# Halving the columns of the first tile's modulation weights ahead of layer 1

**Trace summary.** The page is one execution under the profiler, slowest core; times in us unless marked ns, Lnnn a source line. Parts: engine busy times, 40 slices in busy tenths (PEclk is TensorE's granted clock), DMA queues, the critical chain, the costliest instruction groups (busy, mean ns, idle before and its releaser), DMA issues.

```text
span 259.7 us, 2992 instructions; the slowest of 8 cores (254.5 to 259.7 us)
## 1 busy us (share of the span) xinstructions
PE 246.2 (95%) x1159; PEld 195.1 (75%) x1159; DVE 131.4 (51%) x241; ACT 85.7 (33%) x146; POOL 64.9 (25%) x64
## 2 busy tenths in 40 slices
PE   5969999999959999999999999999999999999992
PEld 4727788448748888887789777788888888888892
DVE  6877332428992942296227612323899255326231
ACT  3116777330001144451118934053400115340000
POOL 5213889302020050009007973060020000000000
PEclk9999998899997988999999999999999999999999
DMA  6999999889000366000040260211000003000111
GB/s 150 293 346 311 261 363 262 268 205 297 29 0 3 162 187 228 3 0 0 11 150 1 103 222 3 82 45 46 3 0 0 0 3 163 0 0 3 73 51 48
DMA packets 11924, 28.39 MB, mean 109 GB/s; under 512 B 1108, under 2 KB 2404, under 8 KB 10880
## 3 DMA queue, kind: packets, MB, share of 16 engines
q1 hardware_dynamic: 11216, 26.81, 32.5%
q0 software_dynamic: 512, 1.12, 1.9%
q10 hardware_dynamic: 176, 0.21, 0.3%
HBM read 22.82 MB, written 5.83 MB: 110 GB/s over the span
## 4 chain that ended last, share of the span: by engine, by line
PE 79%; DMA 8%; DVE 8%; POOL 2%; issue 1%; SPq 1%; ACT 0%; DVEq 0%; ACTq 0%
PE ps_h L940 12%; PE ps_h L942 12%; PE ps_h L941 12%; PE ps_o L948 9%; PE ps_o L950 9%; PE ps_o L949 9%; DMA early<-in_L_cond_ffada_w 4%; DMA x_sb<-in_x 4%; PE ps_o L1023 2%; PE ps_x L914 2%; PE ps_o L1024 2%; PE ps_o L1025 2%; DVE stats L555 2%; PE ps_h L1011 1%; PE ps_h L1013 1%
## 5 line engine op out<-in xcount | busy, mean ns | idle before, releaser
L588 DVE TENSOR_TENSOR h_lo<-whole,h_hi 128x512 fp32r<-128x512 f32 (+1 forms) x40 | 27.3, 682 | 63.8 <-ACT h_hi L445 63.7
L940 PE MATMUL ps_h<-y_hi,w_hi 128*128 128x512 f32 x128 | 51.5, 402 | 0.0
L942 PE MATMUL ps_h<-y_hi,w_lo 128*128 128x512 f32 x128 | 51.3, 401 | 0.0
L941 PE MATMUL ps_h<-y_lo,w_hi 128*128 128x512 f32 x128 | 51.3, 400 | 0.0
L948 PE MATMUL ps_o<-w_hi,h_hi 128*128 128x512 f32 (+1 forms) x128 | 51.2, 400 | 0.0
L950 PE MATMUL ps_o<-w_hi,h_lo 128*128 128x512 f32 (+1 forms) x128 | 49.6, 387 | 0.0
L949 PE MATMUL ps_o<-w_lo,h_hi 128*128 128x512 f32 (+1 forms) x128 | 49.5, 387 | 0.0
L444 ACT ACTIVATE whole<-ps_h,b_all 128x512 f32<-128x512 f32 (+1 forms) x40 | 26.1, 653 | 63.6 <-PE ps_h L942 55.5
L940 PEld LDWEIGHTS ps_h<-y_hi,w_hi 128*128 128x128 f32 x128 | 25.0, 196 | 5.4
L942 PEld LDWEIGHTS ps_h<-y_hi,w_lo 128*128 128x128 f32 x128 | 25.0, 195 | 5.2
L941 PEld LDWEIGHTS ps_h<-y_lo,w_hi 128*128 128x128 f32 x128 | 25.0, 196 | 5.1
(11 more groups left out here) (139 smaller groups left out, 300.4 us busy)
## 6 DMA issues: line engine op xcount, KB each, us to landing
raw<-in_L_cond_ff_w SPq DMA_DIRECT2D x3, 1024.0 KB, 14.4
x_sb<-in_x SPq DMA_DIRECT2D x3, 1024.0 KB, 7.3
out<-x_sb SPq DMA_DIRECT2D x3, 1024.0 KB, 4.1
early<-in_L_cond_ffada_w SPq DMA_DIRECT2D x4, 512.0 KB, 11.1
raw<-in_L_cond_ada_w SPq DMA_DIRECT2D x2, 1024.0 KB, 11.0
raw<-in_L_cond_ssm_w SPq DMA_DIRECT2D x2, 1024.0 KB, 10.1
raw<-in_L_cond_bwd_w SPq DMA_DIRECT2D x2, 1024.0 KB, 9.0
x_sb<-in_x SPq DMA_DIRECT2D x2, 512.0 KB, 6.2
```

The source lines that it names most:

```text
L588: nc.vector.tensor_tensor(h_lo[:, m, 0:width], whole[:, m % 2, 0:width], h_hi[:, m, 0:width].bitcast(F32), ALU.subtract).then_inc(pipe.h_l ...
L940: nc.tensor.matmul(to, cut_hi, hi, start=(k == 0), stop=False)
L941: nc.tensor.matmul(to, cut_hi, lo, start=False, stop=False)
L942: last = nc.tensor.matmul(to, cut_lo, hi, start=False, stop=(k == K - 1))
```

**Starting point.**

| | us |
|---|---|
| time, median of 3 runs | 259.24 (258.98 to 260.58) |
| profiled execution, its own time | 261.48 |
| its span, slowest core (spans of all cores) | 259.7 (254.5 to 259.7) |
| TensorE busy | 246.2 (95%) |
| VectorE busy | 131.4 (51%) |
| ScalarE busy | 85.7 (33%) |

**Computes.**

```python
def _L0_cond_ref(x, t, mask, ...):
    m = mask[:, :, None]
    emb = jax.nn.silu(t) @ ada_w + ada_b
    shift, scale, gate_msa = jnp.split(emb, 3, axis=1)
    norm = _layernorm(x) * (1.0 + scale[:, None]) + shift[:, None]
    norm = jnp.where(m, norm, 0.0)
    fwd = _ssm_fallback(norm, ssm_w1, ssm_b1, ssm_w2, ssm_b2)
    bwd = flip(_ssm_fallback(flip(norm), bwd_w1, bwd_b1, bwd_w2, bwd_b2))
    x = x + gate_msa[:, None] * jnp.where(m, fwd + bwd, 0.0)
    ff_ada = jax.nn.silu(t) @ ffada_w + ffada_b
    shift_mlp, scale_mlp, gate_mlp = jnp.split(ff_ada, 3, axis=1)
    ff_norm = _layernorm(x) * (1.0 + scale_mlp[:, None]) + shift_mlp[:, None]
    h = jax.nn.gelu(ff_norm @ ff_w1 + ff_b1, approximate=True)
    return x + gate_mlp[:, None] * (h @ ff_w2 + ff_b2)
```

**Change tried.** Each third of ffada_w for the first tile is loaded as two halves of 256 columns, in the order scale, shift, two quarters of w1, scale, shift, two quarters of w1; x comes as four loads, one for each column of tokens. The bias rows enter the strips as one more matmul with a row of ones (GpSimd adds 1 to the scale row), so that ScalarE only copies the strips' sums. ScalarE also centres the tile and builds the spreading matrix; VectorE's scaling takes in the factor rstd. Scaling, shifting, transposing and splitting go half by half, and layer 1 computes the first two hidden blocks from the first half of the features, then from the second, with transposes between. Slot finding moves behind the third hidden block, and filler matmuls are fewer and placed otherwise.

```diff
-            for i in range(2):
-                sp.dma_start(x_sb[:, 2 * i:2 * i + 2, :], x_cols[:, 2 * i:2 * i + 2, :]).then_inc(x0_in[i], DMA)
-            for i in range(4):
-                c, k = (1, 0)[i // 2], K // 2 * (i % 2)
-                sp.dma_start(early[:, i // 2, k:k + K // 2, :], third(ffada_w, c)[:, k:k + K // 2, :]
-                             ).then_inc(early_in[i], DMA)
+            sp.dma_start(bias_rows[0:1, :], ffada_b[0:2 * D].rearrange("(o d) -> o d", o=1)).then_inc(first_rows_in, DMA)
+            for j in range(J):
+                sp.dma_start(x_sb[:, j, :], x_cols[:, j, :]).then_inc(x0_in[j], DMA)
...
-            for i in range(2):
-                sp.dma_start(raw[:, 0, :, 2 * P * i:2 * P * i + 2 * P],
-                             w1_columns(ff_w1[:, 2 * P * i:2 * P * i + 2 * P])).then_inc(w1_in[i], DMA)
+            def load_early(h):
+                for i, c in enumerate((1, 0)):
+                    sp.dma_start(early[:, i, :, half(h)], third(ffada_w, c)[:, :, half(h)]).then_inc(early_in[2 * h + i], DMA)
+
+            for h in range(2):
+                load_early(h)
+                sp.dma_start(raw[:, 0, :, half(h)], w1_columns(ff_w1[:, half(h)])).then_inc(w1_in[h], DMA)
...
+            copy_parts(0)
+            act.wait_ge(means_ready, 1)
+            centre(0)
+            centre(1)
+            copy_parts(1)
+            centre(2)
+            centre(3)
             act.wait_ge(w1_in[0], DMA)
             cut_w1(0)
             cut_w1(1)
-            for k in range(K):
-                act.wait_ge(b.x_turned, k + 1)
-                cut(y_hi[:, k, :], ps_o[k][:, :]).then_inc(b.y_hi_ready, 1)
+            copy_parts(2)
+            act.wait_ge(half_scaled, J)
+            cut(scale_b[:, half(0)], ps_h[0][:, half(0)]).then_inc(table_b_set, 1)
+            turned_high(0)
+            act.wait_ge(b.xhat_ready, 2)
+            cut(shift_b[:, half(0)], ps_h[1][:, half(0)]).then_inc(table_b_set, 1)
+            turned_high(1)
+            copy_parts(3)
+            act.wait_ge(b.scaled, J)
+            cut(scale_b[:, half(1)], ps_x[0][:, half(0)]).then_inc(table_b_set, 1)
+            turned_high(2)
+            turned_high(3)
+            act.wait_ge(b.xhat_ready, K)
+            cut(shift_b[:, half(1)], ps_x[1][:, half(0)]).then_inc(table_b_set, 1)
             act.wait_ge(w1_in[1], DMA)
             cut_w1(2)
             cut_w1(3)
...
+            scale_half(0, ps_h[0][:, half(0)])
+            shift_half(0, ps_h[1][:, half(0)])
+            turned_low(0)
+            scale_half(1, ps_x[0][:, half(0)])
+            turned_low(1)
+            shift_half(1, ps_x[1][:, half(0)])
+            turned_low(2)
+            turned_low(3)
...
-            idle_matmuls(10)
...
+            idle_matmuls(4)
...
+            def first_strips(n):
+                i, h = n % 2, n // 2
+                row = bias_rows[0:1, (D, 0)[i]:(D, 0)[i] + D]
+                nc.tensor.matmul(ps_x[i][B * i:B * i + B, half(h)], ones_row[0:1, :], row[:, half(h)], start=True,
+                                 stop=False, tile_position=(0, B * i))
+                pe.wait_ge(early_in[n], DMA)
+                strips(ps_x[i][:, half(h)], early[:, i, :, half(h)], i).then_inc(first_parts, 1)
+
+            def first_table(n, to):
+                pe.wait_ge(first_ready, n + 1)
+                spread_parts(n % 2, to, half(n // 2)).then_inc(first_done, 1)
...
+            first_strips(0)
+            pe.wait_ge(spread_ready, K)
+            first_table(0, ps_h[0][:, half(0)])
+            first_strips(1)
+            idle_matmuls(2)
+            pe.wait_ge(over_ready, 1)
+            first_table(1, ps_h[1][:, half(0)])
+            idle_matmuls(3)
+            first_strips(2)
+            turn_first(0)
+            first_table(2, ps_x[0][:, half(0)])
+            turn_first(1)
+            first_strips(3)
+            first_table(3, ps_x[1][:, half(0)])
...
+            def layer1_first():
+
+                for h in range(2):
+                    for m in range(2):
+                        if h == 0:
+                            pe.wait_ge(w1_lo_ready, m + 1)
+                            pe.wait_ge(table_b_set, m + 1)
+                        for k in range(2 * h, 2 * h + 2):
+                            pe.wait_ge(b.y_lo_ready, k + 1)
+                            last = input_products(m, k)
+                        if h == 0:
+                            turn_first(2 + m)
+                        else:
+                            last.then_inc(b.h_summed, 1)
+                for m in range(2, M):
+                    pe.wait_ge(b.h_hi_ready, m - 1)
+                    pe.wait_ge(w1_lo_ready, m + 1)
+                    for k in range(K):
+                        last = input_products(m, k)
+                    last.then_inc(b.h_summed, 1)
+                    if m == 2:
+                        find_slots()
```

More of the change, by code:

```diff
@@ L55, in build @@
         w2_hi, w2_lo = sb("w2_hi", [P, M, D], F32R), sb("w2_lo", [P, M, D], F32R)
-        with nc.sbuf_tensor("early", [P, 2 * K * D + P], F32) as first:
+        with nc.sbuf_tensor("early", [P, 2 * K * D + 2 * D + P], F32) as first:
             pass
@@ L73, in build @@
         early = first[:, 0:2 * K * D].rearrange("p (i k n) -> p i k n", i=2, k=K)
-        biases = first[0:2 * M, 2 * K * D:2 * K * D + P]
+        bias_rows = first[0:1, 2 * K * D:2 * K * D + 2 * D]
+        biases = first[0:2 * M, 2 * K * D + 2 * D:2 * K * D + 2 * D + P]
         slot_no = finding[0:J, 0:SLOTS]
@@ L86, in build @@
         ident = sb("ident", [P, P])[:, :]
-        one = sb("one", [P, 1])
+        one, ones_row = sb("one", [P, 1]), sb("ones_row", [1, B])
         b1_all = sb("b1_all", [P, 2 * M])
@@ L102, in build @@
         stats, mean_var = sb("stats", [P, J, 6]), sb("mean_var", [P, J, 2])
+        minus_mean = sb("minus_mean", [P, J])
         var_eps, minus_half, rstd = sb("var_eps", [P, J]), sb("minus_half", [P, J]), sb("rstd", [P, J])
@@ L117, in build @@
             sem("mask_in"), sem("cond_in"), sem("first_rows_in"), sem("rows_in"), sem("b1_in"), sem("b2_in"), sem("ff_b2_in"))
-        x0_in = [sem(f"x0_in{i}") for i in range(2)]
+        x0_in = [sem(f"x0_in{j}") for j in range(J)]
         x_in = [sem(f"x_in{t}") for t in range(1, N)]
@@ L127, in build @@
         out_stored = [sem(f"out_stored{t}") for t in range(N)]
-        consts_set, zeros_set, ident_ready, first_zeroed, zeroed = (
-            sem("consts_set"), sem("zeros_set"), sem("ident_ready"), sem("first_zeroed"), sem("zeroed"))
+        consts_set, zeros_set, ident_ready, ones_ready, zeroed = (
+            sem("consts_set"), sem("zeros_set"), sem("ident_ready"), sem("ones_ready"), sem("zeroed"))
         silu_done, cond_turned, siluT_ready, b1_turned, b1_ready = (
@@ L147, in build @@
         centred, x3_fixed = sem("centred"), sem("x3_fixed")
+        plus_one, means_ready, first_parts, first_ready, half_scaled = (
+            sem("plus_one"), sem("means_ready"), sem("first_parts"), sem("first_ready"), sem("half_scaled"))
         spread_ready, parts_done, parts_ready = sem("spread_ready"), sem("parts_done"), sem("parts_ready")
@@ L179, in wait_alone, with half @@
             eng.sem_inc(waited, 1)
+        def half(i):
+            return slice(D // 2 * i, D // 2 * i + D // 2)
         def x_tile(t):
@@ L271, in _ @@
             sp.dma_start(raw[:, 3, :, :], w1_columns(ssm_w1)).then_inc(ssm_in[0], DMA)
-            sp.wait_ge(parts_done, 3)
+            sp.wait_ge(parts_done, 1)
             load_x(1)
@@ L275, in _ @@
             sp.dma_start(gate_b2, to_all(ff_b2)).then_inc(ff_b2_in, DMA)
-            sp.wait_ge(parts_done, 5)
+            sp.wait_ge(parts_done, 3)
             sp.dma_start(raw[:, 0, :, :], w1_columns(bwd_w1)).then_inc(ssm_in[1], DMA)
-            sp.wait_ge(parts_done, 6)
+            sp.wait_ge(parts_done, 4)
             sp.dma_start(raw[:, 1, :, :], w2_rows(ssm_w2)).then_inc(ssm_in[2], DMA)
@@ L345, in _ @@
             count_up(slot_of[:, :], [[P, G]], 0, 1)
+            pool.wait_ge(first_rows_in, DMA)
+            nc.gpsimd.tensor_scalar(bias_rows[0:1, D:2 * D], bias_rows[0:1, D:2 * D], 1.0, None, ALU.add
+                                    ).then_inc(plus_one, 1)
             nc.gpsimd.memset(table_a[:, 0:3, :], 0.0).then_inc(zeroed, 1)
@@ L412, in _ @@
                 act.dma_start(biases[M + HALF:2 * M, :], bwd_b1.rearrange("(m p) -> m p", p=P)).then_inc(b1_in, DMA)
-            act.wait_ge(first_zeroed, 1)
-            act.dma_start(scale_b[0:B, :], to_rows(ffada_b[D:2 * D])).then_inc(first_rows_in, DMA)
-            act.dma_start(shift_b[0:B, :], to_rows(ffada_b[0:D])).then_inc(first_rows_in, DMA)
             def load_table(func):
@@ L449, in _, with copy_parts, centre, turned_high @@
             load_table(ACT.Gelu_apprx_tanh)
+            act.wait_ge(ident_ready, 1)
+            for k in range(K):
+                rows = slice(B * k, B * k + B)
```

(116 more changed lines are left out.)

**Predicted.** TensorE was taken as almost gapless from the first tile's layer 1, so only an earlier, equally dense layer 1 helps. Blocks 0 and 1 ending near 27.9 instead of 29.47 gave net 1.5 us earlier: 257.8 us, range 255.8 to 259.8.

**After the run.** Slower: a run takes 2.1% more time than it did.

The kernel after the change took 264.77 us (264.38 to 265.24, four runs), the kernel before 259.11 in the same comparison: a ratio of 1.0208, with a 95% interval of 1.018 to 1.0236. It is slower by 5.7 us.

What follows compares the result with a forecast made beforehand.

Steps and rivals of the forecast that it cites:

- ScalarE's centring: Before layer 1: centring moves to ScalarE at about 0.6 us each, so first scaling ends near 16 instead of 19.0.
- VectorE's passes: Before layer 1: VectorE still has 2.5 us of scaling, 2.5 of low parts and the shifting between.
- the strongest way to slower: Fewer fillers let TensorE's clock fall before layer 1; 24 matmuls double, adding 5.5: 263.2 us; slower by over 1%: 0.10.
- TensorE waits for the last shift half: Ahead of layer 1: that half arrives about 17.7 us, is copied and spread; layer 1 begins near 20.5, three microseconds earlier.
- Blocks 0 and 1 end near 27.9 instead of 29.47.: First two layer 1 blocks: half, twelve matmuls of 0.23 us, runs before the fourth low part, so they end earlier.
- the last low part: VectorE's fourth low part, an input of layer 1, comes near 25.8 us in place of 25.3.
- the gain of 1.5 us: Whole kernel: net 1.5 us earlier, from blocks 0 and 1 ending near 27.9 instead of 29.47.
- The later wait moves along.: Second tile's low parts: the 2.6 us wait hangs on a load issued after layer 1, so it moves along.
- the only thing that can move the end: From layer 1 on, TensorE is almost without a gap; only an earlier, equally dense layer 1 can move the end.

**Why the prediction was wrong.**

The prediction was 257.8 us, and the kernel took 264.8 against 259.1. The main cause of the 5.7 us is the four one-row matmuls that add the bias rows on TensorE: with them left out the kernel took 260.05 us, 4.7 less. That is no gain either: without the bias matmuls the first two blocks of layer 1 began 1.9 us earlier than in the kernel before, but computed in two halves they ended 0.6 us later.

**The term that the sum left out.** The prediction counted loads, ScalarE's centring and VectorE's passes, and gave the move of the bias rows to TensorE no time. Each of these matmuls passes 256 columns through TensorE's one queue, on one row and 32 columns of the array: 0.99 us three times and 0.54 once, in the chain ahead of layer 1. They do more than fill the queue. With fillers (matmuls whose result nobody reads) on the whole array in their place, as many columns each, the kernel took 261.34 us (one run) and layer 1 began 3.1 us earlier; without anything in their place it began 4.7 us earlier (means of eight cores: 26.6, 23.5, 21.9). So about two thirds of what they cost at layer 1's start is not their length but the clock that stays low while they come between the other work.

**The clock.** The prediction named it as the strongest way to slower, but as a fall that doubles layer 1's first 24 matmuls, at 263.2 us. The time came out near that by luck, for it came another way: the clock did not fall, it rose late, and what ran at half speed was the making of the tables; layer 1's matmuls follow at 0.23 us each. The column of the granted clock shows nothing of it. In the table by stretches of the kernel after (stretch, sum, busy time and count of TensorE, its weight loads, VectorE, ScalarE, GpSimd, then granted clock, DMA share and GB/s) it has 1.00 throughout, though it reads 0.50 between 84 and 86 us, behind a wait of 2.6 us:

```profile
20.00:22.00 2.00, 2.00 (x10) 0.82 (x13) 1.03 (x2) 0.16 (x1) 2.00 (x2) 1.00 1.12 214
22.00:24.00 2.00, 2.00 (x13) 1.25 (x6) 0.00 (x0) 0.83 (x3) 0.22 (x1) 1.00 0.88 206
...
40.00:48.00 8.00, 8.00 (x37) 6.61 (x36) 4.80 (x6) 5.65 (x10) 8.00 (x6) 1.00 0.65 234
```

The low clock is read from the durations: on the slowest core a bias matmul took 0.99 us before some 24.6 us and 0.54 after, and strips, spreads and transposes changed with it: nearly the ratio of the two levels, 1.2 and 2.4 GHz. The Trainium skill, page "TensorE: Matmul & The Clock Gate", section "Part 1: The HAM clock gate (the "warmup" mystery)", says that "the default state is throttled, and activity releases the throttle". The rise agrees; but here TensorE is busy in all of 20 to 24 us by the profile and still slow. More to do early on did not bring the rise forward either: with nine more fillers ahead of the first strips and the bias matmuls kept, the time was 265.02 us and the clock rose early on one core of eight. On that core layer 1 began at 23.2 us, on the others at 26.1 to 28.4.

**"TensorE waits for the last shift half", layer 1 at 20.5.** In the kernel after it waited for none of the four halves, on any core; the loads came in time, and the order of the loads was not the limit. Layer 1 began at 26.6 us, and even with the bias matmuls out at 21.9.

**"Blocks 0 and 1 end near 27.9 instead of 29.47."** On the slowest core they ended at 35.0 us, the end of the last of their 24 matmuls; the mean of the eight cores is 34.3. Their matmuls take 5.5 us, but spread over two transposes and a wait of 0.7 for the last low part they took 7.8, against 5.7 in the kernel before. The prediction had allowed 7.4, on a start at 20.5. Without the bias matmuls they took 8.1, from 21.9 to 30.0, with the last low part finished at 27.7 where the prediction had 25.8. So, apart from the bias matmuls, the start was placed 1.4 us too early and the split 0.7 us too short, and the gain of 1.5 us was gone.

**"The later wait moves along."** The prediction let the later stages, and a wait of 2.6 us on the second tile, move with the end of blocks 0 and 1. In the main they did. In eight-core means that end moved by 4.8 us with the change, by 0.6 without the bias matmuls and by 1.8 with fillers in their place, and the times by 5.7, by 0.6 to 0.9 and by about 2 us. But an earlier layer 1 is not the only thing that can move the end. The wait itself hangs on the load of the second tile's x. On the slowest core TensorE stood 2.1 and 2.6 us there instead of 0.4 and 2.6; as means of the eight cores, 2.7 us in all instead of 1.8. The change isn't shown to be the cause: the kernel before without its ten early fillers stood 3.2 us there. This wait can be shortened. With nine more fillers, without the bias matmuls and with x asked for ahead of a load of 1 MB for the masked layers, the kernel took 255.47 and 256.3 us in two runs on another chip, 4 to 5 less than the 260.58 without that swap, and the second tile's statistics began at 55.8 instead of 59.9 us. That is a gain of its own, which the kernel before may have as well; it was not tried there.

**What the profile of the kernel before hides.** On the slowest core, blocks 0 and 1 ended 5.5 us later, but the strips behind layer 1 only 4.5 us. Between 40 and 48 us the granted clock is 0.81 in the execution of the kernel before that was profiled, and 1.00 in the row of the kernel after above. The second row here is the kernel before without its ten early fillers:

```profile
40.00:48.00 8.00, 8.00 (x32) 6.56 (x31) 2.45 (x3) 4.82 (x9) 6.69 (x6) 0.81 0.91 244
...
40.00:48.00 8.00, 8.00 (x37) 6.63 (x36) 3.40 (x3) 5.88 (x11) 8.00 (x6) 1.00 1.00 201
```

As far as the runs show, it belongs to that execution and not to the kernel: its granted clock over the whole span is 0.978, as the mean of the eight cores, and 0.988 to 0.995 in the 21 runs of the same kernel that took under 261 us beside the experiments. So it hid no loss in the times. It makes the stages behind layer 1 look about 1.7 us later in the kernel before than at a clock of 1.00 (an estimate: layer 1 took 24.7 us in it, and 23.1 without the ten fillers).

**Left open.** The first strips begin 1.5 us later in the kernel after (12.8 against 11.3). Some 0.9 of that goes with the bias matmul ahead of them: without it they begin at 11.9. For the rest, the trace shows VectorE's conversion of the mask at 2.89 us there and 0.96 before, ending together with a fill by GpSimd that the wait for the bias rows had delayed; TensorE's early counts wait for it. No run tested that alone. Nor is it shown what about the one-row matmuls keeps the clock low, only that whole-array fillers in their place do not.

**What to carry to other kernels.**

Work that is moved to the engine with the longest queue needs a row in the sum, however small its operands: here a matmul of one row and 256 columns took 0.54 us at full speed, and four strips of 128 rows together 0.61. Splitting two blocks so that they could start early did not make them end early: they ended behind their last input. Before TensorE has been seen at full speed in a stretch, price everything in it at half speed, and compare the durations of equal instructions over time rather than the column of the granted clock. Before two profiles are compared stage by stage, compare their granted clocks in these stages: one of them may be an execution unlike the others. And look at which loads stand right ahead of the next tile's.

**What the runs showed of the hardware that was not expected.**

- With one-row matmuls of 256 columns in its queue TensorE was at half speed until 20.5 to 25.5 us on the eight cores, 100% busy by the profile toward the end; with whole-array fillers of as many columns in their place it was at full speed by 13.9 to 19.9 us.
- The column of the granted clock read 1.00 while equal instructions took 0.99 and later 0.54 us, and 0.50 later in the same execution.
- A granted clock of 0.81 between 40 and 48 us, on all eight cores, stood in the one profiled execution of the kernel before. The profiled executions of all seven other kernels had 1.00 on all eight, for the same matmuls of layer 1. What lowered it no run shows.
- VectorE's conversion of a 128x16 mask took 2.89 us beside GpSimd's work, 0.96 before (core 0). The Trainium skill, page "SBUF — State Buffer", section "SBUF: two separate sides", tells of a port pair that GpSimd, and VectorE in some of its modes, hold one at a time for a whole instruction. The rows fit that, ending at 5.85 and 5.82 us (VectorE, GpSimd), and so do those of the kernel before, at 4.11 and 4.06; that this conversion is in such a mode no run shows.

```profile
2.96 2.89 DVE L640 CAST mask_f<-mask_u 128x16 f32<-128x16 uint8 x1
...
4.45 1.37 POOL L359 MEMSET table_a<- 128x1536 f32 x1
```
